# A wait on the landing of one gather between units of gathers on GpSimd

## What was changed

The seventh gather (j = 6) of every unit counts up a semaphore of its own, `landed`. At the end of each unit GpSimd waits until that gather has landed before it goes on to the next unit. The transposes of a unit wait for the other seven gathers and for `landed`.

```diff
             gathered = [semp(f"gathered{i}") for i in range(2)]
+            landed = semp("landed")
...
                         pool.indirect_dma_start(
                             out=pairs[b][:, j % 4, F * (j // 4):F * (j // 4) + F], out_offset=None, in_=x,
                             in_offset=bass.IndirectOffsetOnAxis(ap=gix[:, 8 * e + j:8 * e + j + 1], axis=0))\
-                            .then_inc(gathered[b], 16)
+                            .then_inc(landed if j == 6 else gathered[b], 16)
+                    pool.wait_ge(landed, 16 * (e + 1))
...
                 def turn_pairs(p, k):
-                    pe.wait_ge(gathered[k], p.count(1) * 128)
+                    pe.wait_ge(gathered[k], p.count(1) * 112)
+                    pe.wait_ge(landed, 16 * (2 * p.count(0) + k + 1))
```

## The program it belongs to

```python
x = _layernorm(x + gat(x, src, dst, edge_attr_16, ...))      # attention over edges and a loop edge per node
x = _layernorm(x + edge_layer(src, dst, x, edge_attr_3, ...)) # softmax over the edges of a target
# of the first layer, what concerns the change: a logit per edge and head
alpha = a_src_n[src] + a_dst_n[dst] + a_edge   # a_src_n, a_dst_n: projections of x, so rows of x by src and dst
alpha = where(alpha >= 0, alpha, 0.2 * alpha)
```

## The kernel as it stood

| | |
|---|---|
| median of 3 runs | 1677.77 us (1674.77 to 1679.31) |
| the profiled execution, its own time | 1682.05 us |
| span of its trace | 1680.3 us |
| DVE, PE, GpSimd busy, share of the span | 83%, 77%, 63% |
| 300 to 500 us (node stage): DVE, PE, ACT, GpSimd busy of 200 us | 186.1, 173.0, 159.9, 144.0 |
| same stretch: mean share of the 16 DMA engines, moved | 0.62, 190 GB/s |
| gathers of the node stage (L455) | 400, the first at 26.9 us, the last at 597.4 us |

### One profiled run, no edit

One profiled execution on the slowest core, in us unless ns is written; L12 is line 12 of the kernel. 1 busy time (PEld: TensorE's weight loads), 2 busy tenths in 40 slices (PEclk: granted clock), 3 DMA queues, 4 the chain that ended last, 5 costly groups with the idle time before them and its releaser, 6 DMA issues. The chain is left out here.

```text
span 1680.3 us, 21938 instructions
## 1 busy us (share of the span) xinstructions
PE 1287.2 (77%) x5621; PEld 763.1 (45%) x5621; DVE 1389.8 (83%) x2824; ACT 924.0 (55%) x2050; POOL 1052.3 (63%) x1054
## 2 busy tenths in 40 slices
PE   5888888888888830089999984178888888888873
PEld 4656565666656610024444443154444444444431
DVE  2999999999999959859999996049898989888975
ACT  1877877877878830024444441156565656556632
POOL 2777777777777720004777677426777777777775
PEclk9999999999999965579999996569999999999987
DMA  2556556666566570011222121012222222222210
GB/s 83 161 185 192 181 182 197 190 192 186 180 183 203 154 150 3 2 28 34 60 52 59 52 56 46 16 46 48 48 53 53 55 55 56 49 54 54 56 36 15
DMA packets 160220, 155.66 MB, mean 93 GB/s; under 512 B 82412, under 2 KB 102427, under 8 KB 160096
## 3 DMA queue, kind: packets, MB, share of 16 engines
q1 hardware_dynamic: 128096, 124.16, 23.8%
q0 software_dynamic: 32000, 30.10, 9.3%
HBM read 70.73 MB, written 73.04 MB: 86 GB/s over the span
## 5 line engine op out<-in xcount | busy, mean ns | idle before, releaser
L455 POOL DMA_INDIRECT dense_pairs<-in_x_dram,gix x400 | 413.5, 1034 | 184.8 <-issue 128.4
L1360 POOL DMA_INDIRECT second_pairs<-x_table,gix x200 | 206.4, 1032 | 109.1 <-issue 53.6
L1366 POOL DMA_INDIRECT out_dram<-second_orow,last_rows x200 | 217.2, 1086 | 75.3 <-issue 60.6
L481 PE MATMUL twin<-AC,dense_hb 128*128 128x256 f32 x784 | 193.9, 390 | 60.4 <-DVE dense_hb L633 60.4
L992 POOL DMA_INDIRECT x_table<-first_xr,first_stage x200 | 205.3, 1026 | 54.3 <-issue 51.9
L481 PEld LDWEIGHTS twin<-AC,dense_hb 128*128 128x128 f32 x784 | 141.8, 191 | 89.8 <-DVE dense_hb L633 74.4
L986 POOL COPY first_stage<-first_rows 128x4 int32<-128x4 int32 x50 | 10.1, 201 | 198.9 <-POOLq L707 119.8
L473 PE MATMUL bank<-dense_xT,Mblk 128*128 128x512 f32 x196 | 107.0, 628 | 11.3 <-ACT dense_xT L569 11.3
L489 PE MATMUL bank<-prm,dense_xT 128*128 128x128 f32 x784 | 106.6, 279 | 5.4 <-DVE dense_yc L677 2.2
L1039 PE MATMUL twin<-first_zb,Mhead 128*128 128x512 f32 x200 | 109.6, 633 | 0.1
L489 PEld LDWEIGHTS bank<-prm,dense_xT 128*128 128x128 f32 x784 | 95.3, 192 | 12.8 <-DVE dense_yc L677 12.7
(11 more groups left out here) (272 smaller groups left out, 3421.2 us busy)
## 6 DMA issues: line engine op xcount, KB each, us to landing
dense_rows<-in_x_dram SPq DMA_DIRECT2D x98, 256.0 KB
x_table<-dense_xr SPq DMA_DIRECT2D x98, 256.0 KB, 3.0
out_dram<-dense_orow SPq DMA_DIRECT2D x98, 256.0 KB, 3.5
XT<-dense_turned SPq DMA_DIRECT2D x50, 256.0 KB, 2.6
dense_pairs<-in_x_dram,gix POOLq DMA_INDIRECT x400
target_rows<-first_xr SPq DMA_DIRECT2D x50, 128.0 KB, 2.5
second_pairs<-target_rows SPq DMA_DIRECT2D x50, 128.0 KB, 2.9
second_mask<-mask_rows SPq DMA_DIRECT2D x50, 128.0 KB, 2.8
```

The source lines that it names most:

```text
L455: pool.indirect_dma_start(out=pairs[b][:, j % 4, F * (j // 4):F * (j // 4) + F], out_offset=None, in_=x, in_offset=bass.IndirectOffsetOnAx ...
L481: last = nc.tensor.matmul(pGC[b][:, j * 256:(j + 1) * 256], hb[b][:, j * 128:(j + 1) * 128], AC[:, :], start=True, stop=True)
L1360: pool.indirect_dma_start(out=pairs[u.off % 4][:, j, 0:F], out_offset=None, in_=x1, in_offset=bass.IndirectOffsetOnAxis(ap=gix[:, 8 * u.of ...
L1366: pool.indirect_dma_start(out=out, out_offset=bass.IndirectOffsetOnAxis(ap=last_rows[:, 4 * u.off + j:4 * u.off + j + 1], axis=0), in_=oro ...
```

## Expected

It took VectorE to bound the node stage (186.1 of 200 us busy). A landing delay of 1.2 us left 0.3 us a unit over the slack, times 50 units 15 us on 1678 us: forecast 1692 us, range 1673 to 1735.

## Timing with the edit

New time over old: 1.003, so close to no change.

The changed kernel takes 1683.52 us, median of 33 runs (1677.62 to 1689.19), against 1678.25 us for the kernel before, also 33 runs (1672.73 to 1683.72): a ratio of 1.003, 95% interval 1.0021 to 1.0038. It is slower by about 5 us, where 1692 us was forecast. (A ratio is estimated over all runs, and need not be that of the two medians.)

A forecast was written before the change was run, and what follows sets the result against it.

The forecast's parts named there:

- slack of 0.9 us a unit: Node stage, GpSimd: its waits over the usual 0.30 us between gathers, 1.8 us in two units, 0.9 us a unit.
- hidden by the slack up to a threshold: End of each unit on GpSimd: wait free if the seventh gather lands within 1.7 us, hidden up to about 2.6 us.
- the estimate of 2.9 us for the landing: Seventh gather of a unit, from written descriptors to landing: 2.9 us, a delay of 1.2 us a unit.
- the term: Node stage: 0.3 us a unit of delay left over the slack, times 50 units, 15 us.
- the 7.8 us at the stage's end: Last gather of the node stage: from written descriptors to release of the transposes 7.8 us, behind a burst of stores.
- Its lower end: Landing estimate's lower bound: 2.5 us, from a same-size gather in a later stage with DMA engines a fifth busy.
- The way forecast for the other side: Node stage: seventh gather lands within 2.5 us nearly always, time stays at 1678 us; within 0.3% had chance 0.35.

## Review

### Why the direction was right and the size wrong

The changed kernel is slower because its gathers run about 5 us later against the node tiles, and the last unit has no later tile to hide that. Call margin the time from the end of a unit's eighth gather on GpSimd to the start of the unit's transposes on TensorE: it is 3.9 us where it was 9.3 (mean of units 44 to 48, counted from 0). At the end of the node stage TensorE waits for the last unit's gathers 4.1 us longer (9.87 us instead of 5.78). From the transposes of the last unit but one to the last unit's the time grows from 9.98 to 14.23 us, 4.25 us of the 5.3 us by which the medians differ. No unit before it pays: the tiles' pace is 11.52 us a unit against 11.50, at most 1 us over the stage, and from the next stage on both traces need the same 1063 us.

- That VectorE bounds the stage and GpSimd runs beside it with a slack of 0.9 us a unit held. VectorE has 186 us of 200 in both traces. Where the waits ended after the first 38 units, the gathers recovered between 0.3 and 1.2 us a unit.
- That a wait is hidden by the slack up to a threshold held too; the prediction put it at a landing 2.6 us after the seventh gather's descriptors. In the changed kernel the next unit begins 2.44 us after them on average, and the gathers' cycle is then 11.51 us a unit, just the tiles' pace. With the wait moved to the eighth gather the cycle became 10.44 us for eight gathers plus 2.24 us to the next start, 12.68 us against the tiles' 11.50; the transposes then came every 12.67 us and the kernel took 1738.44 us, 3.7% more than before.
- The step that failed is the estimate of 2.9 us for the landing, of which 0.3 us was to be left over the slack, times 50 units, 15 us. With the wait for the eighth gather the next unit began 2.24 us after that gather's descriptors on average (1.61 to 4.20), and behind the seventh it begins after 2.44 us. Both lie under 2.6, so the term is not 15 us but under 1. I had drawn the estimate upwards by the 7.8 us at the stage's end, which is that of the last gather, not of the usual one. Its lower end was too high as well: the page counts the 2.5 us of the later stage's gathers from the start of their row on GpSimd, of which 0.97 us (median) is the writing of the descriptors, and the estimate counted from the end of it. (With the wait for the eighth gather the trace's longest landing is 8.2 us; the transposes of the last gather's unit start 8.3 us after the start of that gather's row and 6.9 us after its end.)
- The Trainium skill ("DMA: Bandwidth & Descriptors", section "Anatomy of one DMA — SWDGE (gpsimd) path") gives about 2.0 us of fixed time and bytes / 436e3 us on top; for a gather of 32 KB that is an estimate of 2.08 us. The fixed time takes in the generation of descriptors there. Counted so, from the start of a gather's row, the trace of the kernel that waits for the eighth has a median of 2.8 us (2.3 to 8.2) over the landings it shows, so the estimate is short by a quarter for the usual gather, and the last one is far above it.
- What the prediction left out is the term that was paid. It asked only whether the gathers' cycle gets longer than the tiles', not what happens to their place while it doesn't. The wait uses up the slack, and with it the gathers' means to come back. In the kernel before, the margin rose from 5.4 us in the second unit to 9.7 in the seventh; with the wait it stood at 1.7 in the third and at about 4 from the ninth on. With the wait in the last 38 units alone the margin held at 8 to 9 us for some 15 units; then a stop of 2.58 us, whose releaser the profile does not show, and two waits for landings of 1.64 and 2.36 us took it to 4.3 us by unit 30, about where it stayed, and the kernel was 0.27% slower. Without any wait on GpSimd a stop of 3.18 us was made good within four units (6.7 to 9.1 us). With the wait in the first 38 units alone the twelve free units at the end brought the margin back to 8.6 us and the last transposes waited 5.75 us, as before, at a ratio of 1.0012 (0.9997 to 1.0026).
- The way forecast for the other side, that the slack takes all of it and the time stays, was true of every unit but the last. That the direction came out as forecast is luck: it was forecast for a cycle longer than the tiles', and the cycle was not longer.

Two rivals. That the split of the count or TensorE's second wait costs the time is refuted: with them but without GpSimd's wait the ratio was 1.0003 (0.9986 to 1.0020). That each wait costs 0.1 us in place is not refuted by the times alone, since 38 waits at the start and 38 at the end have intervals that overlap (ratios 1.0012 and 1.0027); it is by the traces, in which the pace is 11.50 to 11.52 us with and without waits where 0.1 us a wait would make it 11.60. The gap before the last transposes is about 10 us in the kernel before and in the three runs at 1.0003 to 1.0012, and 14 to 15.5 us in the three at 1.0023 to 1.0030; the last gather's descriptors are done 2.2 us after the start of the transposes of the last unit but one in the former, and 6.6 to 7.7 us after it in the latter. The gap is thus shown as the place; that it makes up all of the 5 us is not, 1 us of it lies within what such traces differ by.

Why the margin stays at about 4 us can be read in part from the same traces. In five of them (the wait everywhere, in the first 38, last 12 or last 38 units, or everywhere but in units 20 to 31; 140 of the units 8 to 47 that wait, without four stops that have no releaser), the time from the seventh gather's descriptors to the next unit's start goes with the margin:

| margin, us | units | us to the next start | change of the margin to the next unit, us |
|---|---|---|---|
| under 3.5 | 13 | 1.79 | +0.75 |
| 3.5 to 4.5 | 91 | 2.43 | -0.07 |
| 4.5 to 7.2 | 10 | 3.01 | -0.80 |
| 7.5 to 8.3 | 10 | 2.08 | +0.46 |
| over 8.3 | 16 | 2.35 | -0.45 |

So the margin is drawn to about 4 us from both sides, and there is a second place near 8 us where gathers that were up with the tiles can stay until a stop takes them out of it. What in the tiles' traffic makes the landing depend on the place is open; no run moved the stores.

### What to carry to other kernels

A wait that stays within the slack of a side engine costs nothing per turn, yet it takes away the slack with which that engine makes up for late turns; look at what its lag costs where nothing comes after to hide it, at the last turn. Before a wait is priced, its threshold is to be worked out (here a cycle of 10.5 us plus the landing against 11.5 us), since moving it by a single gather of 1.25 us turned 5 us into 62. And an experiment on something that a rare event sets off needs a stretch long enough to hold one, and a trace beside the time: with twelve waits the margin stayed near 8 us and nothing was paid, with thirty-eight it held there for some 15 units and then fell to 4 within three.

### What was not expected of the hardware

With the wait for the eighth gather the next unit began 2.24 us on average after the descriptors of a gather of 128 rows, while the DMA engines were 0.55 busy, with single ones up to 4.2 us. The last gather of the stage took 7.4 to 8.0 us to the transposes in every trace with the wait on none, on some or on all seventh gathers, while stores of the last tiles were issued close together; that the stores are the reason is not shown.

GpSimd stops now and then between gathers with no releaser in the profile, in every trace at unit 27 or 28 (1.2 to 3.3 us). In the kernel before it is 2.05 us at the second gather of unit 28, with stops of 2.05 and 2.01 us at the same place of units 14 and 42; in the one after it is 2.55 us at the first gather of unit 28.

At the start of the stage the two traces differ though the code on TensorE is the same: three groups of matmuls in a row took 2.08, 1.06 and 2.81 us (from 35.40 us on) in the kernel before and 1.12, 0.60 and 1.89 us (from 35.20) in the one after, 2.3 us more in all, with a granted clock of 1.00 (2.4 GHz) in the stretches from 34 to 42 us of both; the rows do not show why. This put the tiles of the profiled execution of after 2.4 us ahead, and hid about half of the loss from a comparison of the spans.
